# Issuing the loads of a recurrence's tiles from ScalarE's queue, half a block later

## What was changed

The loads of x1 for block 2 and later are no longer issued by SyncE right behind the store of the same tile. ScalarE issues them, at its second group after the next border: group 1 for half 1, group 9 for half 0. There it waits for the store of the tile to have landed, which was issued half a block earlier, and then issues the load. The other half's store is under way on SyncE at that time. ScalarE's loop over blocks is unrolled by two, with the first and the last block outside it.

```diff
-        def load_x1(sp, c, blk, p):
-            sp.dma_start(x1_t[c][p][:], x1_s[c][bass.ds(blk, 1)].rearrange("o c s t -> (o c) s t")).then_inc(x1_in[c][p], 16)
+        def load_x1(eng, c, blk, p):
+            eng.dma_start(x1_t[c][p][:], x1_s[c][bass.ds(blk, 1)].rearrange("o c s t -> (o c) s t")).then_inc(x1_in[c][p], 16)
...
-                def reload(c, blk, p, stored):
-                    sp.wait_ge(out_st[c][p], stored * 16 * (B // 2))
-                    settle(sp)
-                    load_x1(sp, c, blk, p)
...
                     late_block(2 * k + 1, 1)
-                    reload(1, 2 * k + 3, 1, turns + k + 1)
                     early_block(2 * k + 1, 1)
                     loads_r(2 * k + 3, 1, start + (2 * k + 2) * NG)
-                    reload(0, 2 * k + 3, 1, turns + k + 1)
                     late_block(2 * k + 2, 0)
-                    reload(1, 2 * k + 4, 0, late_stored + k + 2)
                     early_block(2 * k + 2, 0)
                     loads_r(2 * k + 4, 0, start + (2 * k + 3) * NG)
-                    reload(0, 2 * k + 4, 0, turns + k + 2)
...
         def scan_scalar(act):
-            def block_steps(group, used, n=NG):
+            def block_steps(group, used, n=NG, loads={}):
 
                 for g in range(n):
+                    if g in loads:
+
+                        c, blk, p, stored = loads[g]
+                        act.wait_ge(out_st[c][p], stored * 16 * (B // 2))
+                        load_x1(act, c, blk, p)
                     for u in range(GS):
...
-                with act.Fori(0, NB) as k:
-                    block_steps(w * SWEEP + k * NG + WARM, w * SWEEP + k * NG)
+                turns, late_stored = w * (NB // 2), w * (NB // 2 + 1)
+
+                def block(k, loads):
+                    block_steps(w * SWEEP + k * NG + WARM, w * SWEEP + k * NG, NG, loads)
+
+                block(0, {})
+                with act.Fori(0, NB // 2 - 1) as k:
+                    block(2 * k + 1, {1: (1, 2 * k + 2, 0, late_stored + k + 1), NG // 2 + 1: (0, 2 * k + 2, 0, turns + k + 1)})
+                    block(2 * k + 2, {1: (1, 2 * k + 3, 1, turns + k + 1), NG // 2 + 1: (0, 2 * k + 3, 1, turns + k + 1)})
+                block(NB - 1, {1: (1, 0, 0, late_stored + NB // 2)})
```

More of the change, by code:

```diff
@@ L371, in scan_dma @@
                 store(1, 0, NG // 2, T // 2, T, 0)
-                reload(1, 2, 0, late_stored + 1)
                 early_block(0, 0)
                 loads_r(2, 0, start + NG)
-                reload(0, 2, 0, turns + 1)
                 with sp.Fori(0, NB // 2 - 2) as k:
                     late_block(2 * k + 1, 1)
-                    reload(1, 2 * k + 3, 1, turns + k + 1)
                     early_block(2 * k + 1, 1)
                     loads_r(2 * k + 3, 1, start + (2 * k + 2) * NG)
-                    reload(0, 2 * k + 3, 1, turns + k + 1)
                     late_block(2 * k + 2, 0)
-                    reload(1, 2 * k + 4, 0, late_stored + k + 2)
                     early_block(2 * k + 2, 0)
                     loads_r(2 * k + 4, 0, start + (2 * k + 3) * NG)
-                    reload(0, 2 * k + 4, 0, turns + k + 2)
                 late_block(NB - 3, 1)
-                reload(1, NB - 1, 1, turns + NB // 2 - 1)
                 early_block(NB - 3, 1)
                 loads_r(NB - 1, 1, start + (NB - 2) * NG)
-                reload(0, NB - 1, 1, turns + NB // 2 - 1)
                 late_block(NB - 2, 0)
-                reload(1, 0, 0, late_stored + NB // 2)
                 early_block(NB - 2, 0)
```

## The program it belongs to

```python
x = x + _L0_conv_ref(_ln_c(x), ...)          # this is x1
t = _to_tokens(x)
t = t + _L0_ffn_ref(_ln_t(t), W, V, gamma, beta)

# _L0_ffn_ref
Wx = ((flat - mean) * jax.lax.rsqrt(var + BN_EPS) * gamma + beta).reshape(B, T, H)
def step(yt, wx_t):
    yt = jax.nn.sigmoid(wx_t + yt @ Vt)
    return (yt, yt)
_, ys = jax.lax.scan(step, y0, jnp.swapaxes(Wx, 0, 1))
```

## The kernel as it stood

| what | value |
|---|---|
| time, median of 3 | 4917.37 us (4916.5 to 4919.73) |
| profiled execution | 4918.55 us, span 4916.7 us |
| busy over the span: PE, DVE, ACT, POOL | 96%, 86%, 79%, 77% |
| recurrence | from about 3849 us to the end |
| chain that ended last, largest share | SyncE's issue of the stores, 12% of the span |
| VectorE waiting for a load of x_t, 4000 to 4800 us | 84.2 us in 20 waits |
| a load of x_t, issue to landing, median | 12.7 us |
| a 512 KB piece of a store, issue to landing, median | 8.5 us |

### One profiled run, no edit

One profiled execution on the slowest core, in us unless ns is written; L12 is line 12 of the kernel. 1 busy time (PEld: TensorE's weight loads), 2 busy tenths in 40 slices (PEclk: granted clock), 3 DMA queues, 4 the chain that ended last, 5 costly groups with the idle time before them and its releaser, 6 DMA issues. The chain is left out here.

```text
span 4916.7 us, 147191 instructions
## 1 busy us (share of the span) xinstructions
PE 4703.6 (96%) x38254; PEld 4414.4 (90%) x38254; DVE 4236.2 (86%) x13980; ACT 3904.6 (79%) x10332; POOL 3784.7 (77%) x5129
## 2 busy tenths in 40 slices
PE   7899999999999999999999999999987999999996
PEld 6799999999999999999999999999976999999995
DVE  7899999999999999999999999999966788777774
ACT  5688888888888888888888888888865777777674
POOL 5688888888888888888888888888864677777774
PEclk9999999999999999999999999999998999999998
DMA  2255555555555555555555555555558699999999
GB/s 58 90 151 147 151 145 147 148 146 150 146 150 145 147 146 150 145 148 146 146 150 146 149 146 147 146 150 148 149 137 239 201 246 256 257 245 263 260 252 205
DMA packets 1849192, 822.43 MB, mean 167 GB/s; under 512 B 1251680, under 2 KB 1776864, under 8 KB 1844576
## 3 DMA queue, kind: packets, MB, share of 16 engines
q1 hardware_dynamic: 1844704, 818.82, 63.4%
q10 hardware_dynamic: 4224, 1.05, 0.1%
HBM read 415.96 MB, written 269.48 MB: 139 GB/s over the span
## 5 line engine op out<-in xcount | busy, mean ns | idle before, releaser
L536 POOL TENSOR_TENSOR x_t<-x_t,y 128x512 f32<-128x512 f32 x512 | 774.0, 1536 | 341.4 <-ACT y L452 341.4
L452 ACT ACTIVATE y<-bank,zbias 128x128 f32<-128x128 f32 x2112 | 776.8, 368 | 302.1 <-PE bank L429 125.4
L411 PE MATMUL bank<-th_t,WzT 128*128 128x128 f32 x4224 | 831.9, 280 | 72.4 <-DVE th_t L487 72.3
L429 PE MATMUL bank<-y,VT 128*128 128x128 f32 x4216 | 885.6, 292 | 0.7 <-ACT y L452 0.6
L706 PEld LDWEIGHTS bank<-WqT,xh 128*128 128x128 f32 x4096 | 538.1, 192 | 245.3 <-issue 245.3
L487 DVE TENSOR_TENSOR th_t<-x_t,bank 128x512 f32<-128x512 f32 x528 | 543.5, 1030 | 217.1 <-PE bank L411 121.7
L411 PEld LDWEIGHTS bank<-th_t,WzT 128*128 128x128 f32 x4224 | 653.9, 196 | 77.9 <-DVE th_t L487 51.2
L855 ACT ACTIVATE onT<-bank,orstd 128x128 f32<-128x128 f32 x1920 | 548.8, 369 | 136.8 <-POOL orstd L947 136.5
L429 PEld LDWEIGHTS bank<-y,VT 128*128 128x128 f32 x4216 | 638.1, 191 | 9.8 <-ACT y L452 2.0
L837 ACT ACTIVATE thT<-bank,srstd 128x128 f32<-128x128 f32 x1920 | 548.8, 369 | 82.0 <-POOL srstd L928 51.8
L969 POOL TENSOR_TENSOR rstd<-veps,minus_half 128x4 f32<-128x4 f32 x512 | 531.3, 1038 | 76.4 <-POOL veps L965 1.9
(11 more groups left out here) (147 smaller groups left out, 11450.5 us busy)
## 6 DMA issues: line engine op xcount, KB each, us to landing
x_t<-x_scratch SPq DMA_DIRECT2D x34, 4096.0 KB, 12.7
xin<-in_x SPq DMA_DIRECT2D x512, 256.0 KB, 2.9
qin<-q_image SPq DMA_DIRECT2D x512, 256.0 KB, 2.7
x2in<-in_x SPq DMA_DIRECT2D x512, 256.0 KB, 2.9
out<-x_t SPq DMA_DIRECT2D x248, 512.0 KB, 8.5
x_scratch<-x1o SPq DMA_DIRECT2D x768, 128.0 KB, 2.1
x_scratch<-x1o SPq DMA_DIRECT2D x512, 64.0 KB, 1.8
r_t<-r_scratch SPq DMA_DIRECT2D x68, 64.0 KB, 2.0
```

Source lines behind the costliest of these rows:

```text
L411: i = pe.matmul(z_b[c][g % 2][:, u * CC:(u + 1) * CC], WzT[:], th_t[c][:, g % 2, u, :], start=(u == 0), stop=False, skip_group_check=True)
L429: pe.matmul(z_b[c][g % 2][:, u * CC:(u + 1) * CC], VT[:], last, start=False, stop=(u == GS - 1), skip_group_check=True).then_inc(pre_ps[c], 1)
L452: act.activation(y[c][:, g % RING, u, :], z_b[c][g % 2][:, u * CC:(u + 1) * CC], ACT.Sigmoid, bias=zbias[:]).then_inc(y_sb[c], 1)
L536: pool.tensor_tensor(dst, dst, y[c][:, g % RING, :, :].rearrange("p u q -> p q u"), ALU.add).then_inc(slot_free[c], 1)
```

## Forecast, written ahead of the run

Transfers were taken to bound the recurrence at 33.4 us per half block; 2.4 us gained less 0.8 us charged gives 1.6 us for each of some 28 half blocks, 45 to 50 us, so 4869 us, range 4832 to 4930.

## On the chip

The kernel now needs 0.63% more time.

| | before | after |
|---|---|---|
| time, median | 4917.86 us (4916.5 to 4919.73) | 4949.1 us (4945.72 to 4952.23) |
| ratio | | 1.0063, 95% interval 1.0046 to 1.0081 |
| last sigmoid of the chain starts at | 4873.2 us | 4904.9 us |

The kernel became 0.6% slower, by 31 us, all of it inside the recurrence: the last sigmoid of the chain that ended last starts 31.7 us later, and what follows it, mostly stores, has nearly the same length, 4916.7 - 4873.2 = 43.5 us before and 4948.1 - 4904.9 = 43.2 us after.

What follows compares the result with a forecast made beforehand.

Steps and rivals of the forecast that it cites:

- the gap at the border: At each half-block border of the recurrence: the one queue runs empty before the load; closing this gains 2.4 us.
- the load beside a store: In the recurrence: an x1 load running beside a store takes 16 to 18 us, against 12.7 us alone.
- the charge for ScalarE's wait: In ScalarE's sigmoid chain: waiting in order for the earlier store costs 0.8 us per half block, stalls and mixing loss.
- The other side: In the recurrence: queues share by bytes, load takes 25 us or more, late store holds ScalarE; 4950 us, chance 0.19.

## Afterwards

### Why the prediction was wrong

**The main cause.** ScalarE, which carries the chain of sigmoids, now waits in order for a store that has not landed. Half 1's store takes 34.8 us from its first issue to its landing; ScalarE is at its wait 31.7 us after that first issue, some 3 us too early, and TensorE, VectorE and GpSimd stop with it. With the loads and their waits moved one group (3.9 us) later and nothing else changed, the waits for stores vanished and the kernel took 4901.1 us in place of 4949.1, 17 us less than the kernel before. The clock adds to it: behind the stall of 3.93 us TensorE's granted clock was 0.50 (1.2 GHz) for 6.5 us, so that 28 matmuls took nearly the time of 55 at full clock (64 in 7.5 us). A second stall of ScalarE, at the jump back of its doubled loop, takes the place of the first in every second block; both have to go for the full gain.

**Right: the gap at the border.** The prediction said that the one queue ran empty before each load, and that a queue for each would bring a half block from 33.4 us to about 30.9. With both long stalls of ScalarE taken out (the loop written out in full and the waits one group later) a half block took 31.2 us, the transfers rose from 255 to 273 GB/s, and the kernel took 4870.9 us, 47 us less than before. There SyncE begins half 0's store at 4081.9 us, 5.6 us before half 1's has landed at 4087.5; in the kernel before it begins behind the landing and the load. How much of the gain is the closed gap and how much a better sharing of the transfer engines was not measured apart. That time is close to the 4869 us of the prediction, but it is of a kernel that the change did not make, and two errors cancel in it. The prediction took 1.6 us from each of 28 half blocks. The kernel with both edits gained 2.2 us, and from some 21 half blocks only: until about 4160 us the kernel before waited 1.8 us in all for a load, so there was nothing to gain there.

**Right: the load beside a store lands in time.** The estimate was 16 to 18 us; it landed in 13.6 us (12.7 alone), and VectorE waited for no load. The Trainium skill ("DMA: Bandwidth & Descriptors", the section on queues, rings and completion order) says that each transfer engine round-robins between its queues packet by packet. The trace agrees as far as it goes: a 4 MB load was not held to the pace of the store beside it. The store gave way instead: SyncE's issue of its third piece took 12.4 us while the load ran, and the whole store of half 1 took as long as on the one queue behind a load (34.8 us, and 34.3 to 34.9 before).

**Wrong: the charge for ScalarE's wait.** The prediction noticed that the store lands about when ScalarE comes to it, and charged 0.8 us per half block for stalls and mixing. The ten steady blocks between the loads at 4099.56 and 4779.29 us took 68.0 us each, 34.0 per half block, against 31.2 without the long stalls: the term was 2.8 us, more than the 2.4 us that the closed gap was to bring, so the sum turns to a loss. Of these 2.8 us the wait for the store, with the slow clock behind it, makes 1.6 to 2.3: a half block took 32.4 us with the waits moved and the jump left in, and 33.5 with the jump taken out and the waits left. The rest, 0.5 to 1.2, is the jump. The store's time stood in the chain of the kernel before, from the first issue of a store to the landing of its last piece, for half 0 and then half 1:

```profile
4155.42 0.55 SPq L351
...
4178.90 6.63 DMA out<-x_t
...
4186.90 0.57 SPq L351
...
4212.27 8.91 DMA out<-x_t
```

These are 30.1 us for half 0 and 34.3 for half 1, where eight groups take 30.9. I did not subtract, and took the two halves for alike; nor did I count the slow clock behind a stall. The 215 GB/s from which I took the pace of a store are half 0's too. In half 1's store the same trace has 193:

```profile
4202.00:4205.00 3.00, 3.00 (x18) 3.00 (x18) 2.81 (x4) 1.34 (x4) 0.00 (x0) 0.61 1.36 193
```

Half 1's tiles go to out shifted by half a block; that the shift is the cause was not tested. (In this trace the load of r is L330; L376 is SyncE's loop over the blocks.)

**Missing: the doubled loop.** The prediction did not mention that ScalarE's loop body became two blocks long. At each jump back ScalarE stood still for 5 us (29.9 us in six stalls of 800 us), between two instructions of the loop itself. It did so too in the kernel before with nothing but the loop doubled, while the packets of the instruction queue rose from 215 to 259 (250 in the changed kernel). With the loop written out in full the stalls were gone, though the instruction queue still moved 241 packets, so the count by itself shows no stall. In the changed kernel one packet of 8 KB of that queue starts inside the stall from 4023.2 to 4028.2 us, at 4026.3, and takes 0.5 us; in the kernel before none moves from 4080 to 4225 us. This points to the body being fetched again at every turn. The Trainium skill ("Runtime: NRT & Kernel Launch", instruction fetch mechanics) says that a taken branch to a target outside the buffer's two pages forces a fetch before execution goes on. The trace agrees in the stalls and the packets. The packet's own 0.5 us are a tenth of the stall, and what the rest of the 5 us consists of is not shown.

**How the two add up.** They don't simply add. A stall at the jump makes ScalarE late for half 1's next store, so in every second block it stands in for the wait. With the jump removed alone the kernel took 4939.6 us (9.5 us gained), with the waits moved alone 4901.1 (48.0 gained), with both 4870.9 (78.2 gained). With the waits already moved, the jump is worth 30 us.

**Where the 31 us arose.** Steady blocks took 68.0 us after and 66.8 before, which makes 1.1 x 10 = 11 us over the ten blocks measured. Most of the rest came early. The kernel before could run at the engines' pace for its first blocks, since its loads were ahead: up to 4160 us VectorE waited 1.8 us for a load. The changed kernel stalled from its third load on ScalarE on (4.7 us ending at 3963.7). From 3849 to 4100 us its ScalarE did 486 sigmoids where it had done 526, and 40 x 30.9 / 64 = 19 us.

**The other side.** The way to a slower kernel was named with 4950 us, and its second half, a late store that holds ScalarE, is what happened. Its first half, two queues that share by bytes and a load that takes 25 us, is not. The agreement of the time is partly luck. The chance of 0.19 was too low for a wait that I had placed on the bounding chain with no margin.

### What to carry to other kernels

A wait moved to another engine's queue is free only if that engine comes to it later than what it waits for: subtract the two times, count the whole way from first issue to last landing and not the busy time, and do it for each tile, since two that look alike can differ (30.1 and 34.3 us here). On the engine that carries the chain, leave a margin, and ask whether it is there only because something else stalls: one group was enough while the jump stalled ScalarE, and waits of up to 2.6 us came back without the jump. Look also at what a change does to loop bodies and jumps: a stall can hide as long as another resource sets the pace and cost in full once that one is relieved, so test two suspects together as well as apart.

### What the runs showed of the hardware that was not expected

- A loop of ScalarE with two blocks (256 sigmoids) in its body stood still for about 5 us at each jump back, up to 6.2 us, with the transfer engines busy; one 8 KB packet of the instruction queue moved inside such a stall. With one block in its body the profile names no such stall.
- Behind a stall of 4 to 5 us of the chain TensorE's granted clock was 0.50 for the next 6.5 us in the stretches shown, and behind some stalls only for about half as long (0.50 from 4437.8 to 4441.2 us, 1.00 in the 3.4 us behind). Shorter stalls can do it too: the kernel before shows 0.61 from 4202 to 4205 us. In the kernel with waits of at most 2.6 us the mean over 800 us was 1.00, though one such wait, 2.29 us, was followed by 0.50 from 4464.0 to 4467.4 us.
- Stores of half 1, whose place in out is shifted by half a block, moved 193 GB/s with the transfer engines' share at 1.36; those of half 0 moved 215 GB/s at 1.04.
- A 4 MB load took 13.6 to 14.4 us (median) beside a store of small pieces, against 12.7 us alone, and both together moved 273 GB/s against 255 one after the other.
